# Turning the probabilities ahead of the output products in each slot of a decoder layer

**Profiler page.** How to read it: one execution, slowest core, us unless ns; L and a number is a source line. 1 busy time by engine, 2 the same in 40 slices (tenths; PEclk the granted TensorE clock), 3 DMA queues, 4 the chain that set the end, 5 groups by cost and what they waited for, 6 DMA issues and landing times.

```text
span 1577.4 us, 32696 instructions
## 1 busy us (share of the span) xinstructions
PE 1534.2 (97%) x10492; PEld 1396.1 (89%) x10492; DVE 1326.1 (84%) x3435; ACT 1117.8 (71%) x2995; POOL 1005.0 (64%) x853
## 2 busy tenths in 40 slices
PE   8999999999999999999999999999999988989998
PEld 7899999999999999999999999999899977878786
DVE  6776688889889888898898989898989897877964
ACT  6877787877787878787878787878787865234333
POOL 2555586757676767676767667676767563644644
PEclk9999999999999999999999999999999998999999
DMA  7776444424441444244424441445144522112121
GB/s 245 243 256 209 156 144 141 129 67 152 148 144 50 154 153 141 62 154 154 141 61 149 142 159 48 125 151 180 48 128 154 167 65 97 58 68 94 60 89 54
DMA packets 81641, 202.62 MB, mean 128 GB/s; under 512 B 10432, under 2 KB 11072, under 8 KB 81472
## 3 DMA queue, kind: packets, MB, share of 16 engines
q1 hardware_dynamic: 81472, 200.53, 40.3%
HBM read 120.80 MB, written 37.75 MB: 101 GB/s over the span
## 4 chain that ended last, share of the span: by engine, by line
PE 81%; DVE 9%; issue 3%; POOL 2%; ACT 2%; DMA 1%; DVEq 1%; SPq 0%; POOLq 0%; ACTq 0%
PE bank L546 24%; PE bank L548 23%; PE bank L547 23%; PE bank L670 5%; PE bank L615 2%; DVE ED L1366 1%; PE bank L616 1%; PE bank L653 1%; PE bank L661 1%; DVE PS L1325 1%; DMA SW<-QB 1%; PE bank L685 1%; DVE OTl L1269 1%; ACT Xh L768 0%; DVE RO L1280 0%
## 5 line engine op out<-in xcount | busy, mean ns | idle before, releaser
L546 PE MATMUL bank<-Xh,W 128*128 128x256 f32 x1280 | 357.4, 279 | 3.6 <-DVE Vl L1242 1.5
L548 PE MATMUL bank<-Xh,W 128*128 128x256 f32 x1280 | 356.2, 278 | 0.0
L547 PE MATMUL bank<-Xl,W 128*128 128x256 f32 x1280 | 355.8, 278 | 0.0
L1050 POOL TENSOR_TENSOR Ql<-RC,Qh 128x512 fp32r<-128x512 f32 x127 | 168.8, 1329 | 191.9 <-ACT Qh L768 191.7
L783 ACT ACTIVATE S<-S,NM 128x128 f32<-128x128 f32 (+1 forms) x512 | 229.0, 450 | 68.7 <-DVE NM L1181 67.7
L1038 POOL TENSOR_TENSOR SW<-SW,tables 128x512 f32<-128x512 f32 x128 | 175.4, 1370 | 125.0 <-DMA SW<-QB 125.0
L546 PEld LDWEIGHTS bank<-Xh,W 128*128 128x128 f32 x1280 | 241.5, 189 | 5.5 <-issue 2.8
L548 PEld LDWEIGHTS bank<-Xh,W 128*128 128x128 f32 x1280 | 241.2, 188 | 0.0
L547 PEld LDWEIGHTS bank<-Xl,W 128*128 128x128 f32 x1280 | 241.0, 188 | 0.0
L768 ACT ACTIVATE PTh<-bank 128x384 fp32r<-128x384 f32 x256 | 125.1, 489 | 148.7 <-PE bank L670 147.6
L768 ACT ACTIVATE S<-S,RL 128x128 f32<-128x128 f32 (+1 forms) x512 | 204.4, 450 | 31.7 <-DVE RL L1188 31.3
(11 more groups left out here) (161 smaller groups left out, 4428.1 us busy)
## 6 DMA issues: line engine op xcount, KB each, us to landing
W<-kept SPq DMA_DIRECT2D x140, 512.0 KB, 4.5
SW<-QB SPq DMA_DIRECT2D x256, 128.0 KB, 2.3
kept<-W SPq DMA_DIRECT2D x40, 512.0 KB, 4.8
XR<-XR SPq DMA_DIRECT2D x64, 128.0 KB, 2.3
RO<-in_xn SPq DMA_DIRECT2D x16, 512.0 KB, 4.0
KVT<-in_ctxt SPq DMA_DIRECT2D x16, 512.0 KB, 4.8
mixed<-RO SPq DMA_DIRECT2D x16, 512.0 KB, 4.5
XR<-in_xt SPq DMA_DIRECT2D x15, 512.0 KB, 4.2
```

The source lines that it names most:

```text
L546: nc.tensor.matmul(dst, lhs[0], rhs[0], start=first, stop=False)
L547: nc.tensor.matmul(dst, lhs[0], rhs[1], start=False, stop=False)
L548: return nc.tensor.matmul(dst, lhs[1], rhs[0], start=False, stop=last)
L1050: gp.tensor_tensor(Q[1][:, :, :], RC[:, i % 2, :, :], Q[0][:, :, :], ALU.subtract).then_inc(q_lo, 1)
```

**Starting point.**

| | before |
|---|---|
| time, median of three | 1581.77 us |
| time of the profiled execution | 1579.19 us |
| its span | 1577.4 us |
| TensorE busy | 1534.2 us, 97% |
| VectorE busy | 1326.1 us, 84% |
| ScalarE busy | 1117.8 us, 71% |
| GpSimd busy | 1005.0 us, 64% |
| share of the chain that ended last | TensorE 81%, VectorE 9% |
| mean granted clock of TensorE | 0.992 |

**Task.**

```python
q = (x @ Wq + bq).reshape(B, T, H, HD); k = (x @ Wk + bk).reshape(B, T, HKV, HD); v = (x @ Wv + bv).reshape(B, T, HKV, HD)
q = _rope(q, cos, sin); k = _rope(k, cos, sin)
...
scores = jnp.einsum('bgjtd,bjsd->bgjts', q, k) * scale
scores = jnp.where(mask[None, None, None], scores, -jnp.inf)
wei = jax.nn.softmax(scores, axis=-1)
out = jnp.einsum('bgjts,bjsd->bgjtd', wei, v)
...
return out @ Wo + bo
...
x = _layernorm(x + attn(x)); x = _layernorm(x + wkv(w, u, x, ctx)); x = _layernorm(x + ffn(x))
```

**Modification.** In each slot the three turns are asked for between the projections and the output products, and no longer behind the output products and the turns of the tail. The waits in front of them are the same.

```diff
@@ slot(n) of TensorE @@
                 else:
                     heads_q(n)
                     extra(n)
+                g = head_of(n, L_T)
+                if g is not None:
+                    pe.wait_ge(normed, g + 1)
+                    above(pe, pt_lo, g)
+                    if g == 0:
+                        pe.wait_ge(const_in, 16)
+                    for k in range(3):
+                        last = nc.tensor.transpose(pt_ps[:, k * P:(k + 1) * P], S[:, g % 2, k * P:(k + 1) * P], Ident[:, :])
+                    last.then_inc(turned, 1)
                 g = head_of(n, L_WO)
                 if g is not None:
                     s, h = g // HEADS, g % HEADS
...
                         last.then_inc(y_turned, 1)
-                g = head_of(n, L_T)
-                if g is not None:
-                    pe.wait_ge(normed, g + 1)
-                    above(pe, pt_lo, g)
-                    if g == 0:
-                        pe.wait_ge(const_in, 16)
-                    for k in range(3):
-                        last = nc.tensor.transpose(pt_ps[:, k * P:(k + 1) * P], S[:, g % 2, k * P:(k + 1) * P], Ident[:, :])
-                    last.then_inc(turned, 1)
```

**After the run.** New time over old: 1.0084, so slower.

The changed kernel takes 1594.75 us (median of four runs, 1593.55 to 1596.05), the kernel before 1581.79 us: the ratio is 1.0084, 95% interval 1.0070 to 1.0097. It is slower by 13 us.

What follows compares the result with a forecast made beforehand. TensorE, busy 97%, was taken as the bound; stalls for PTl of near 3.1 us per 32 slots, over eight stretches, gave 25 us, less a fifth: plus 20 us, so 1602 us, range 1588 to 1614.

Steps and rivals of the forecast that it cites:

- TensorE bounds the kernel, and the change can only take slack away: TensorE, busy 97% of the span, bounds; no work is removed, the three turns only come 1.37 us earlier in 256 slots.
- the earlier work of ScalarE: Earlier turns relieve ScalarE, which isn't the limit; no gain was counted for it.
- The wait is for PTl, and the probabilities are ready: Turns would wait for VectorE's PTl; probabilities were ready at least 0.4 us ahead in the slots read.
- 0.66 us plus 0.1 us for the signal, twice in 32 slots, where the turns follow the sum of the accumulators: Slot at 650 us: PTl ends 0.66 us after products could start; 0.76 us with signal, twice per 32 slots.
- 0.30 and 0.36 us, plus 0.1 each, in two more kinds of slot: Slots at 601 and 691 us, late PTl: per 32 slots, 0.46 us once and 0.40 us twice.
- the eight stretches: Stretches of 32 slots, each losing near 3.1 us; eight give 25 us.
- The prediction's own way to a smaller loss: Stalled TensorE hands VectorE slack back, smaller stalls vanish, only the eight worst at 0.76 us are paid: 6 us, 1588 us.
- Some 0.3 us in 32 slots without slack: Further slots with no slack for PTl add some 0.3 us per 32 slots.
- The fifth that the forecast took off: A fifth off the 25 us, for the first and last stretch and slack a stall gives the next slot.

**Why the prediction was right, and where its sum was too large.**

**The main cause.** The kernel is slower because TensorE, which makes its instructions one behind the other, meets the turns' wait for VectorE's low part of the previous head (PTl, which is read out of the same PSUM bank that the turns write) before the output products and no longer behind them. Its wait for PTl grew from 1.4 us in one wait to 20.3 us in 27. Of this, 12.6 us stand in 15 of 256 slots. Nearly all that counts is lost in the 16 slots (one of 16) in which the recurrent mix of a batch, the tail, begins, where VectorE adds the accumulators of a batch for 1.27 us ahead of the maxima and PTl: with the early place in those 16 slots alone the kernel took 1594.82 us, as much as with all 256 turns moved (1594.75), and with the late place kept in those 16 alone it took 1582.57 us against 1581.51 before. That it is the wait and not the place was shown by leaving the turns early everywhere and only making PTl ahead of the maxima in those 16 slots: 1586.43 against 1582.52, so 9 of the 13 us were gone. The sum alone isn't enough: it also stands in seven slots further on in every second tail, where PTl ended 0.35 to 0.46 us after TensorE had reached the output products before, against 0.67 to 1.07 us in 15 of the 16, and those seven lost 0.3 us together.

The Trainium skill, page "PSUM — Partial Sum Buffer", section "Engine vs sequencer instructions", says that the products of TensorE start and complete in program order, while a weight load may overlap with products under way. The trace agrees: in the changed kernel, at 660 us, the turns were held 0.54 us by PTl, and the output products, whose inputs were ready, began 0.27 us behind the turns' start and not before.

**"TensorE bounds the kernel, and the change can only take slack away": right in the outcome.** Busy times moved by less than 2.5 us, and the kernel got slower. But the forecast also put the earlier work of ScalarE at nothing, as ScalarE isn't the limit, and that step failed: the early turns moved VectorE too, as the small slots below show.

**"The wait is for PTl, and the probabilities are ready": right.** Of the 256 turns, 27 had a wait of over 0.15 us for PTl, 20.3 us in all. The turns' weight loads, which bring the probabilities into TensorE, waited 5.6 us in 5 waits for them (2.1 in 2 before), all in the first and last slots.

**"0.66 us plus 0.1 us for the signal, twice in 32 slots, where the turns follow the sum of the accumulators": right within a tenth, in part by luck.** TensorE fell back by 8.9 us in 13 such slots in the middle of the run, 0.69 us each. The slot that was read (at 650 us) was the mildest of them: in the 13, PTl ended 0.81 us late on average before, not 0.66, and the signal takes 0.14 to 0.15 us, which makes 0.96. The early turns of the other slots took 0.28 us of that back. With the early place in the 16 slots alone it was 11.9 us, 0.92 each.

**"0.30 and 0.36 us, plus 0.1 each, in two more kinds of slot": the term that was mis-sized.** Such slots stand 6 and 8 slots behind the beginning of a tail. The first kind lost 0.15 us a time instead of 0.40, and the second 0.05 us instead of 0.46. That is 2 x 0.25 + 0.41, near 1 us in 32 slots, or 7 to 8 us over the eight stretches. The forecast took PTl to come where it came before, and it came 0.4 to 0.6 us earlier in TensorE's slot.

The prediction's own way to a smaller loss, a stall of TensorE that hands its slack to VectorE, isn't what did it. The traces of two other kernels tell: one keeps the late place where a tail begins, and so has no stall there; the other has the early place only there, and has the largest stalls. The start of PTl, measured from its slot's first score product, moved against before by (mean, us):

```
slots behind the beginning of a tail      6      8      0
all turns early                       -0.41  -0.59  -0.28
late only where a tail begins         -0.44  -0.59  -0.26
early only where a tail begins        -0.01  -0.01  -0.05
```

In the slot that was at 691 us before, the first score product and PTl are, with the late place kept where a tail begins, 2.70 us apart:

```profile
688.93 0.28 PE L615 MATMUL bank<-KHL,Qh 128*128 128x256 f32 x1
...
691.63 0.55 DVE L1176 TENSOR_TENSOR PTl<-bank,PTh 128x384 fp32r<-128x384 f32 x1
```

With the early place only there they are 3.29 us apart, as before (3.30):

```profile
694.99 0.36 PE L615 MATMUL bank<-KHL,Qh 128*128 128x256 f32 x1
...
698.28 0.55 DVE L1176 TENSOR_TENSOR PTl<-bank,PTh 128x384 fp32r<-128x384 f32 x1
```

So the early turns of the ordinary slots bring VectorE forward, with or without a stall. By which path was not isolated. In the slot ahead of the one that was at 681 us, with the late place kept where a tail begins, ScalarE copies the turned probabilities 1.4 us earlier in TensorE's slot, GpSimd starts an operation on the queries 0.37 us earlier, and a scan of VectorE takes 0.93 us instead of 1.21.

**"Some 0.3 us in 32 slots without slack": right in size, not shown in its cause.** The slots 13 behind the beginning of a tail (one is at 635 us before) lost 2.6 us over 14 of them, 0.37 us in 32. But the same slots lost 2.2 us with the early place only where a tail begins, and 2.7 us with the turns behind the output products in every slot.

**What the sum left out.** In the slot behind the beginning of a tail TensorE gets 2.4 us back over the run: before, a turn of the tail waited there 0.3 to 0.6 us for VectorE, in four slots, and after the stall it no longer needs to. The fifth that the forecast took off (5 us) was less than this and the 7 to 8 us above. So the sum came to 20 us and 13 were measured. The direction, the wait for PTl as the cost and the range hold; the shift of VectorE was not in it.

**A rival that falls.** A weight load behind the turns could be what costs, as the product behind them is longer. Before, this load stood in front of the first score product, whose mean duration was 366 ns and is now 302; after, it stands in front of the first output product, 395 ns before and 436 now. Per slot that is 64 ns less in one place and 2 x 41 ns more in another (two such products a slot), so the move is nearly even: 0.02 us a slot at most, 5 us over the run if it all lay on the path. The kernel with the late place kept only in the 16 slots, so with 240 early turns, holds these durations too (435 ns) and is at 1.0004 of before, so it does not carry the loss.

**What stays open.** Some 4 us of the 13 are left with PTl made early in the 16 slots, and 1 us (within the noise) with the turns late there. In the first of these kernels TensorE still waits over 0.3 us for PTl in two of the 16, 0.73 and 2.34 us. The slots 6 behind the beginning of a tail lose 2.5 us in its trace and 0.2 us or nothing in the kernels whose turns are late there, so they are a cost of the early place. The growth 13 slots behind isn't shown to be one. The rest wasn't told apart.

**What to carry to other kernels.**

When a group of instructions is moved forward on the engine that bounds the kernel, compare, slot by slot, when its last input is ready with when the new place is reached; the average over the run (an engine 84% busy) says nothing, since here 16 slots of 256 carried the loss. Then ask what else starts sooner by the move: here the early turns brought VectorE 0.4 to 0.6 us forward in the slots whose loss was forecast too large. To tell that from slack that a stall hands over, look at a kernel with the move but without the stall. And where ready work can stand ahead of a wait, leave it there: with the turns behind the output products but ahead of the tail's turns the kernel took 1579.21 us against 1581.51.

**What the runs showed of the hardware.**

An elementwise operation of GpSimd on two operands in SBUF (128x512, median 1.30 us) took 2.23 to 2.27 us when it began 0.04 to 0.06 us after a VectorE scan of 1.22 us that also reads two operands in SBUF. That was in seven slots of the kernel with PTl ahead of the maxima everywhere. In seven slots of the kernel before it took 1.62 to 1.64 us when it began 0.67 to 0.69 us into such a scan. Both are 0.2 us less than the rest of the scan plus 1.30 us (2.47 and 1.83), nearly as if GpSimd had been held until the scan was over. The other way round, a scan that began 0.03 us into the GpSimd operation took 2.35 us. The Trainium skill, page "SBUF — State Buffer", section "SBUF: two separate sides", describes a port pair that VectorE and GpSimd share as an exclusive lock, which a VectorE operation with two SBUF inputs takes against a GpSimd operation that reads SBUF, and whichever starts first keeps it for its whole length. The durations agree with that within 0.2 us.

So a reordering on VectorE can make an operation on another engine longer by 1 us without touching it. TensorE then waited 0.47 us for it.
